# Message bias by a matmul of ones, and message banks read straight by ScalarE and VectorE

## The edit

The bias, replicated on all partitions before, is now loaded into 33 rows of `bstage`. In `bmsg`, zero elsewhere, row 0 holds its high part and row 32 the rounded rest. For each message pair a matmul with `ones` as weights and `bmsg` as the moving operand opens the bank's accumulation. ScalarE takes relu straight from the bank, VectorE the low part from the bank and `msgh`; `mt` and the addition are gone. TensorE may fill a bank again once the low part is taken. The order of some operations around them is changed.

```diff
 (ScalarE, first batch)
+                for k in range(2):
+                    hi_msg(0, k)
                 exps(0, 0)
                 exps(0, 1)
-                for k in range(2):
-                    hi_msg(0, k)
-                    hi_A(0, k)
-                exps(0, 2)
                 for k in range(2, NT // 2):
                     hi_msg(0, k)
+                exps(0, 2)
+                for k in range(2):
+                    hi_A(0, k)
...
 (VectorE, first batch)
                 low_msg(0, 0)
+                low_msg(0, 1)
                 mask(0, 0)
-                low_msg(0, 1)
                 mask(0, 1)
                 low_msg(0, 2)
+                low_msg(0, 3)
                 mask(0, 2)
-                for k in range(3, NT // 2 + 1):
-                    low_msg(0, k)
...
-    bmsg = f.spare.sb("bmsg", [P, 2 * D])
+    bmsg = f.spare.sb("bmsg", [P, 2 * D], F32R)
+    ones = f.spare.sb("ones", [P, P], F32R)
-    mt_ = f.h.sb("mt", [P, 2, 2 * D])
+    bstage = f.h.sb("bstage", [SQ + 1, 2 * D])
...
 (sync)
-            sp.wait_ge(wo, NM)
+            sp.wait_ge(f.streams, f.ND)
             for k in range(2):
-                sp.dma_start(bmsg[:, k * D:(k + 1) * D], t["b_msg"]).then_inc(mb, 16)
+                sp.dma_start(bstage[:, k * D:(k + 1) * D], t["b_msg"][0:SQ + 1]).then_inc(mb, 16)
...
 (gpsimd)
+            pool.wait_ge(wo, NM)
+            nc.gpsimd.memset(bmsg[:, :].bitcast(F32), 0.0).then_inc(hb, 1)
+            nc.gpsimd.memset(ones[:, :].bitcast(F32), 1.0).then_inc(hb, 1)
...
 (ScalarE)
+        def hi_bias():
+            act.wait_ge(mb, 32)
+            act.wait_ge(hb, 2)
+            for row in (0, SQ):
+                nc.scalar.copy(bmsg[row:row + 1], bstage[row:row + 1]).then_inc(bh, 1)
         def hi_rows(b, h):
+            if first(b) and h == 0:
+                hi_bias()
...
         def hi_msg(b, k):
-            act.wait_ge(mg_t, 4 * b + k + 1)
+            act.wait_ge(mg_m, 4 * b + k + 1)
-            nc.scalar.activation(high, mt_[:, k % 2, :], ACT.Relu).then_inc(mg_h, 1)
+            nc.scalar.activation(high, pP[k % 2][:, :], ACT.Relu).then_inc(mg_h, 1)
...
 (VectorE)
+        def low_bias():
+            v.wait_ge(bh, 2)
+            nc.vector.tensor_tensor(bmsg[SQ:SQ + 1], bstage[SQ:SQ + 1], bmsg[SQ:SQ + 1].bitcast(F32), ALU.subtract).then_inc(bl, 1)
         def operands(b, h):
             v.wait_ge(vh_r, 2 * b + h + 1)
+            if first(b) and h == 0:
+                low_bias()
...
         def low_msg(b, k):
-            if first(b) and k == 0:
-                v.wait_ge(mb, 32)
-            if k < NT // 2:
-                v.wait_ge(mg_m, 4 * b + k + 1)
-                if not (first(b) and k < 2):
-                    v.wait_ge(mg_l, 4 * b + k - 1)
-                nc.vector.tensor_tensor(mt_[:, k % 2, :], pP[k % 2][:, :], bmsg[:, :], ALU.add).then_inc(mg_t, 1)
-            if k:
-                v.wait_ge(mg_h, 4 * b + k)
...
-                nc.vector.scalar_tensor_tensor(low, mt_[:, (k - 1) % 2, :], 0.0, high,
-                                               ALU.max, ALU.subtract).then_inc(mg_l, 1)
+            v.wait_ge(mg_h, 4 * b + k + 1)
...
+            nc.vector.scalar_tensor_tensor(low, pP[k % 2][:, :], 0.0, high, ALU.max, ALU.subtract).then_inc(mg_l, 1)
...
 (VectorE, body of a batch)
-                if n in (1, 2, 3) and not first(b):
+                if n in (1, 2) and not first(b):
                     low_msg(b, n + 1)
...
                         if nxt:
-                            low_msg(b + 1, 0)
                             mask(b + 1, 0)
                     (arg_n if n % 2 else bias_rz)(*gate_tile(b, p))
             if nxt:
-                low_msg(b + 1, 1)
                 mask(b + 1, 1)
+                for k in range(2):
+                    low_msg(b + 1, k)
                 mask(b + 1, 2)
...
 (TensorE; multiply_s waits for mg_l in place of mg_t as well)
         def multiply_msg(b, pair):
             if pair < 2:
                 pe.wait_ge(vl_r, 2 * b + pair + 1)
             else:
-                pe.wait_ge(mg_t, 4 * b + pair - 1)
+                pe.wait_ge(mg_l, 4 * b + pair - 1)
+            if first(b) and pair == 0:
+                pe.wait_ge(bl, 1)
+            nc.tensor.matmul(pP[pair % 2][:, :], ones[:, :], bmsg[:, :], start=True, stop=False)
             for k in (2 * pair, 2 * pair + 1):
...
-                    for c in range(DC)])
+                    for c in range(DC)], start=False, stop=k % 2 == 1)
```

More of the change, by code:

```diff
@@ L1079, in nodes_stage @@
     hs = m.sem("n_constants_set")
+    hb = m.sem("n_msg_bias_rows_set")
     ch_r = m.sem("n_xcT_hi_ready")
@@ L1090, in nodes_stage @@
     mg_m = m.sem("n_msg_multiplied")
-    mg_t = m.sem("n_msg_biased")
+    bh = m.sem("n_msg_bias_hi")
+    bl = m.sem("n_msg_bias_lo")
     mg_h = m.sem("n_msg_hi_ready")
@@ L1443, in low_msg @@
         def low_msg(b, k):
-            if first(b) and k == 0:
-                v.wait_ge(mb, 32)
-            if k < NT // 2:
-                v.wait_ge(mg_m, 4 * b + k + 1)
-                if not (first(b) and k < 2):
-                    v.wait_ge(mg_l, 4 * b + k - 1)
-                nc.vector.tensor_tensor(mt_[:, k % 2, :], pP[k % 2][:, :], bmsg[:, :], ALU.add).then_inc(mg_t, 1)
-            if k:
-                v.wait_ge(mg_h, 4 * b + k)
-                low = msgl[:, 2 * k - 2:2 * k, :].rearrange("p a b -> p (a b)")
-                high = msgh[:, 2 * k - 2:2 * k, :].rearrange("p a b -> p (a b)").bitcast(F32)
-                nc.vector.scalar_tensor_tensor(low, mt_[:, (k - 1) % 2, :], 0.0, high,
-                                               ALU.max, ALU.subtract).then_inc(mg_l, 1)
+            v.wait_ge(mg_h, 4 * b + k + 1)
+            low = msgl[:, 2 * k:2 * k + 2, :].rearrange("p a b -> p (a b)")
+            high = msgh[:, 2 * k:2 * k + 2, :].rearrange("p a b -> p (a b)").bitcast(F32)
+            nc.vector.scalar_tensor_tensor(low, pP[k % 2][:, :], 0.0, high, ALU.max, ALU.subtract).then_inc(mg_l, 1)
         def mask(b, n):
@@ L1599, in multiply_s @@
                 if h == 0 and not first(b):
-                    pe.wait_ge(mg_t, 4 * b)
+                    pe.wait_ge(mg_l, 4 * b)
                 products(nc, pP[h][0:SR, :], [(wseh[:, c, :], wsel[:, c, :], xhi[:, b, c, sl], xlo[:, b, c, sl])
```

## The program it belongs to

```python
x = _layernorm(x + _L0_gnn_ref(x, adj, W1, b1, W2, b2, fusion_w), axis=-1)   # x: (16, 1024, 256)
# layer 1
x_conv = transpose(relu(bn(conv17(relu(bn(conv1(xc))))) + xc))
s = x @ w_se.T + b_se
sq = jnp.sum(s * s, axis=-1)
dist = sq[:, :, None] + sq[:, None, :] - 2.0 * jnp.einsum('bnd,bmd->bnm', s, s)
A = jnp.exp(-dist) * mask                       # mask: adj, (16, 1024, 1024)
msg = jax.nn.relu(x @ w_msg.T + b_msg)          # (16, 1024, 256)
x_nmp = jnp.einsum('bnm,bmd->bnd', A, msg)
gi = concatenate([x_conv, x_nmp], axis=-1) @ w_ih.T + b_ih
gh = x @ w_hh.T + b_hh
# gates r, z, n from gi and gh, then
x = _layernorm(x + (1.0 - z) * n + z * x, axis=-1)
```

## The kernel as it stood

| what | value |
|---|---|
| median of 3 runs | 378.93 us (378.44 to 381.69) |
| the profiled execution's own time | 378.04 us |
| its span, slowest core | 376.2 us (cores 367.6 to 376.2) |
| PE busy | 335.5 us (89%), 1565 matmuls |
| DVE busy | 289.5 us (77%) |
| ACT busy | 155.3 us (41%) |
| chain that ended last | PE 40%, DVE 34%, issue 11%, ACT 9%, DMA 4% |

### Profiler output for the unedited kernel

One profiled execution on the slowest core, in us unless ns is written; L12 is line 12 of the kernel. 1 busy time (PEld: TensorE's weight loads), 2 busy tenths in 40 slices (PEclk: granted clock), 3 DMA queues, 4 the chain that ended last, 5 costly groups with the idle time before them and its releaser, 6 DMA issues.

```text
span 376.2 us, 4510 instructions; the slowest of 8 cores (367.6 to 376.2 us)
## 1 busy us (share of the span) xinstructions
PE 335.5 (89%) x1565; PEld 260.8 (69%) x1565; DVE 289.5 (77%) x523; ACT 155.3 (41%) x257; POOL 37.0 (10%) x59
## 2 busy tenths in 40 slices
PE   3989966985999998999796999998999979989992
PEld 1356655864888876658664787786888858868882
DVE  1417847899887988899999776778758777886875
ACT  1357756154436233363375534635232443231211
POOL 1122000000022101400000000000000000000342
PEclk9989978898999998999899999999899999999997
DMA  7999960000157905506456412103221231100110
GB/s 201 268 300 303 287 239 2 0 0 0 30 84 118 189 2 84 84 2 184 151 158 178 139 32 83 56 2 95 77 68 53 75 84 57 30 28 28 44 44 28
DMA packets 23311, 36.52 MB, mean 97 GB/s; under 512 B 2328, under 2 KB 15128, under 8 KB 23288
## 3 DMA queue, kind: packets, MB, share of 16 engines
q1 hardware_dynamic: 19144, 30.65, 26.8%
q0 software_dynamic: 3856, 5.51, 9.2%
q10 hardware_dynamic: 288, 0.08, 0.1%
HBM read 26.79 MB, written 4.19 MB: 82 GB/s over the span
## 4 chain that ended last, share of the span: by engine, by line
PE 40%; DVE 34%; issue 11%; ACT 9%; DMA 4%; SPq 1%; POOL 1%; DVEq 0%; POOLq 0%; ACTq 0%
PE f_pY L83 23%; PE f_pT L83 6%; DVE Dlo L632 4%; DMA w<-in_l_w 4%; PE f_pH L83 3%; PE f_pY L925 3%; DVE Alo L1469 3%; ACT whi L401 2%; DVE y L718 2%; DVE y L733 2%; ACT Dhi L466 2%; DVE wlo L660 2%; ACT E L1326 2%; DVE rz L1491 1%; PE f_pY L934 1%
## 5 line engine op out<-in xcount | busy, mean ns | idle before, releaser
L83 PE MATMUL f_pY<-Dhi,whi 128*128 128x512 f32 x140 | 58.2, 415 | 10.8 <-DVE wlo L657 5.3
L83 PE MATMUL f_pY<-Dlo,whi 128*128 128x512 f32 x140 | 57.1, 408 | 0.0
L83 PE MATMUL f_pY<-Dhi,wlo 128*128 128x512 f32 x140 | 56.8, 406 | 0.0
L83 PEld LDWEIGHTS f_pY<-Dhi,whi 128*128 128x128 f32 x140 | 27.6, 197 | 19.1 <-DVE wlo L657 6.5
L466 ACT CAST Dhi<-Dt 128x1036 fp32r<-128x1036 f32 x18 | 18.2, 1056 | 50.8 <-DVE Dt L689 21.8
L1463 DVE TENSOR_TENSOR E<-E,adj 128x512 f32<-128x512 f32 x32 | 22.0, 688 | 21.2 <-ACT E L1326 21.2
L83 PEld LDWEIGHTS f_pY<-Dhi,wlo 128*128 128x128 f32 x140 | 27.6, 197 | 6.9
L83 PEld LDWEIGHTS f_pY<-Dlo,whi 128*128 128x128 f32 x140 | 27.7, 198 | 6.4
L1362 ACT ACTIVATE th<-rz 128x512 f32<-128x512 f32 x16 | 10.1, 633 | 52.1 <-DVE rz L1491 52.1
L83 PE MATMUL f_pY<-Ahi,msgh 128*128 128x512 f32 x64 | 26.4, 413 | 5.5 <-DVE Alo L1469 5.3
L632 DVE TENSOR_TENSOR Dlo<-Dt,Dhi 128x1036 fp32r<-128x1036 f32 x18 | 21.4, 1233 | 6.7 <-ACT Dhi L466 6.7
(11 more groups left out here) (236 smaller groups left out, 816.5 us busy)
## 6 DMA issues: line engine op xcount, KB each, us to landing
adj<-in_adjT SPq DMA_DIRECT2D x32, 256.0 KB, 2.9
w<-in_l_w SPq DMA_DIRECT2D x10, 512.0 KB, 12.1
even<-in_conv_w SPq DMA_DIRECT2D x2, 1152.0 KB, 20.5
x<-in_x SPq DMA_DIRECT2D x4, 512.0 KB, 19.3
odd<-in_conv_w SPq DMA_DIRECT2D x2, 1024.0 KB, 20.8
y<-xlo POOLq DMA_DIRECT2D x4, 512.0 KB, 7.0
n_x<-x_scratch SPq DMA_DIRECT2D x16, 128.0 KB, 2.4
out<-outt SPq DMA_DIRECT2D x16, 128.0 KB, 2.0
```

The source lines that it names most:

```text
L83: last = nc.tensor.matmul(out, a, b, start=start and k == 0, stop=stop and k == len(steps) - 1)
```

## Timing with the edit

The kernel now needs 0.73% more time.

| | before | changed |
|---|---|---|
| median, 20 runs each | 378.81 us (375.71 to 381.69) | 380.36 us (379.48 to 393.47) |
| ratio | 1 | 1.0073, 95% interval 1.0049 to 1.0096 |
| the profiled execution's own time | 378.04 us | 380.47 us |
| its span, slowest core | 376.2 us | 378.7 us |

The account below looks back on a forecast made before the run. The prediction asked who sets the pace at three places: first batch +1.1 us, between the batches +0.5 us on gapless TensorE, second batch 0. In all +1.6 us, 380.5 us, range 377.8 to 382.5.

Parts of the forecast that it names:

- The sign and the class: Whole kernel: slower by 1.6 us, within 1% of the kernel before, chance 0.84.
- One VectorE pass more for the bias row: First batch, ahead of the convolution sums: subtracting the bias row costs VectorE about 0.6 us more.
- Two bias matmuls, 0.5 us, in the first batch: First batch, after the later bank release: two matmuls at 0.23 us each, more at a lower clock.
- delays the first gather about as much: First batch: ScalarE's adjacency split, now after four relus, delays the first gather about like the mask's 1.1 us.
- The first-batch term: First batch, all delays together: +1.1 us.
- saved passes that the forecast had put at nothing: First batch: VectorE passes saved end in the wait for the next adjacency mask, so they gain nothing.
- Between the batches, +0.5 us: Between batches TensorE runs pairs and gate products without a gap, so two bias matmuls add 0.5 us.
- Second batch, 0: Second batch, pairs three and four: +0.5 us matmuls, +0.1 us relu and subtraction, -0.6 us last low part; sum 0.
- the removed last pass: Second batch: the last low part, which stood alone on the chain, gives -0.6 us.
- That +0.1: Second batch: relu and subtraction (0.63 + 0.68) replace addition and subtraction in line, +0.1 us.
- None but the last stands where VectorE alone sets the end: Both batches: of eight additions removed, only the second batch's last one stands where its saving comes back.
- The way to a slower kernel: First batch: TensorE idles longer, its clock drops in the gathers, the delay grows to 4 us, kernel 383.5 us.

Follow-up runs that it names:

- all three edits: Changed kernel without the bias row's VectorE pass, with the first adjacency splits early again and without bias matmuls: ratio 1.0003 (0.9969 to 1.0037) to the kernel before.

## Looking back

### Why the prediction was right, and what it missed

The forecast was 380.5 us, slower by 1.6 us, "no change within 1%". Measured were 380.36 us in the median, and by the ratio +2.8 us (1.9 to 3.6); core beside core the traces give +2.5 us. The sign and the class held. The sum was too small by about a microsecond, and the closeness of the medians flatters it.

**Main cause.** The kernel became slower because the added costs stand on the path and almost nothing that was saved comes back. In the first batch the extra VectorE pass for the bias row costs 0.8 us, the later adjacency splits 0.6 us and two bias matmuls 0.5 us; two more matmuls between the batches cost 0.45 us, and the second batch adds 0.1 to 0.2 us. With the pass, the late splits and all bias matmuls taken out, the ratio to the kernel before was 1.0003 (0.9969 to 1.0037). Of the eight bias additions taken out (5.5 us of VectorE), the slowest cores get back only the last one of the second batch (0.6 us). The reason in the first batch is that VectorE's own pass still stands between the message bank and TensorE: TensorE idles 2.68 us before message pair three, until VectorE is through with its convolution sums and has made one pass on the bank. That pass comes at the same time whether it is the addition or the low part: without the added costs pair three starts 20.5 us after the last weight pass, as it did before the change. TensorE's late end of the convolution step then holds the gathers back, and the saved passes become waits (1.89 and 1.45 us before two low parts). When the banks were freed at the relu, with the low parts of the messages left zero, the wait vanished: for the first pair the relu is done 8 us earlier (175.1 us, against the low part's end at 183.6 us). The first gather came 3.0 to 4.5 us sooner than in the changed kernel, and the kernel ran at 0.992 of the one before.

**One VectorE pass more for the bias row, 0.6 us.** It is on the path, as said, and measures 0.77 us at the first message pass; without it the first batch is 0.8 to 0.9 us shorter. One partition by 512 takes 0.68 us, as long as 128 by 512 (0.69 us). The Trainium skill, "VectorE: DVE Perf Modes", section "Why `tensor_reduce` can't reduce along partition axis", calls each of the 128 lanes an independent pipeline; the trace agrees, as 127 idle lanes save no time.

**Two bias matmuls, 0.5 us, in the first batch.** 0.47 us at the end of the convolution step; without any bias matmul the first batch is 0.5 to 0.7 us shorter.

**The later adjacency split "delays the first gather about as much", so nothing is added.** This is the step that failed. The prediction took two delays side by side and kept the larger. They are in series: splits, weight casts, VectorE's low parts of the weights, first gather. The gather came 2.22 us late on the slowest core, not 1.1, and the gathers as a whole 1.84 us late. With the splits put back early alone, the first gather came 1.0 us sooner and the first batch took 0.57 us less. The first-batch term was 1.9 us on the cores that set the time, in place of 1.1. On cores that kept their clock it was 1.2 us, but that nearness is luck: the same 1.9 us of costs, less 0.7 us of saved passes that the forecast had put at nothing.

**Between the batches, +0.5 us.** Measured +0.47, and 0.45 went when the matmuls went.

**Second batch, 0.** Measured +0.14 us on the slowest core and +0.2 on cores whose clock did not fall there. By parts, two matmuls were 0.46 us (0.5 forecast) and the removed last pass -0.6 us, as forecast. Relu and low part in line in place of addition and low part were forecast at +0.1 us and came to +0.26 to +0.39, by what stays when the matmuls are left out. That +0.1 does not follow from the durations beside it either, by which relu and low part (0.63 + 0.68) are shorter than addition and low part (0.69 + 0.68).

**"None but the last stands where VectorE alone sets the end."** True on cores with a low clock stretch: without the bias row's pass, the late splits and the bias matmuls their first batch took 52.6 us, as before the change. Not true on cores that kept their clock: 51.2 against 51.85 us, a gain of 0.7 us that the slowest cores did not see.

**The way to a slower kernel: more idle time, a lower clock, 383.5 us.** The low stretch was there already: on six of eight cores before and five after, in message pairs three and four and not in the gathers. It cost 0.75 us in the first batch before and 1.5 us after. With the additions gone but the other costs taken out as well it still cost 1.4 us, so it is the missing additions that made it dearer: before the change VectorE was busy for 3.74 of 4 us beside it, after it for 2.10. That difference, 0.7 us, is what separates a loss of 1.2 us at full clock from 1.9 us. A part of the mechanism was real, but the first batch's delay grew to 1.9 us by it and not to 4.

What stays open is the second batch's clock. A low stretch that cost about 1.55 us fell there on three cores of eight before the change and six after; on four without the bias row's pass and two with the early splits; and on one each without bias matmuls, with all three edits, and with the banks free at the relu. One execution of each does not tell cause from chance.

### What to carry to other kernels

Ask which engine stands last between a buffer and its next use, and how long it is busy elsewhere before it gets there. Taking work off that engine brings nothing while its last pass still comes at the same time; letting another engine's earlier pass free the buffer brought the first gather forward by 3 to 4.5 us here, in a kernel that left the low parts of the messages out. Small set-up work, even on one partition, costs a full pass if it is queued on an engine without gaps, and when two delays feed the same instruction, check whether they are parallel or in series before keeping only the larger.

### What the hardware showed that was not expected

- A wait of 2.3 to 2.8 us on TensorE had a stretch at the 1.2 GHz level begin within 1.5 us of its end on 11 of 16 cores in the two kernels and not on the other five, with the same program. A wait of 1.8 to 1.9 us (no pass for the bias row) had it on four of eight cores, one of 3.1 to 3.2 us (no bias matmul) on all eight; when the wait was removed, none had it. What such a stretch costs depends on who sets the pace: 0.75 us before, 1.5 us after the change.
- ScalarE's relu over 128x512 took 599 ns from a PSUM bank and 632 ns from SBUF; VectorE's low part took 692 and 683 ns.
